# Output bias of attention: from an addition on GpSimd to matmuls of one row

**Profile.** One profiled execution on the slowest core, in us unless ns is written; L12 is line 12 of the kernel. 1 busy time (PEld: TensorE's weight loads), 2 busy tenths in 40 slices (PEclk: granted clock), 3 DMA queues, 4 the chain that ended last, 5 costly groups with the idle time before them and its releaser, 6 DMA issues.

```text
span 733.5 us, 15429 instructions
## 1 busy us (share of the span) xinstructions
PE 639.5 (87%) x5118; PEld 579.2 (79%) x5119; DVE 407.1 (55%) x1001; ACT 350.9 (48%) x626; POOL 240.4 (33%) x192
## 2 busy tenths in 40 slices
PE   2778998997989640699999999999999999999993
PEld 2546666666667440699999999999999999999993
DVE  5755887888978674345334454345363354333331
ACT  4355555557546340545436464354554454353440
POOL 2401142453455427653313222231322313132231
PEclk9999999999999765799999999999999999999997
DMA  7301323523427216373623535335335223232332
GB/s 243 95 21 36 102 80 96 159 66 105 145 68 258 82 64 215 100 204 53 161 50 44 159 44 162 54 44 155 51 87 117 50 42 49 51 44 46 44 51 22
DMA packets 74651, 68.23 MB, mean 93 GB/s; under 512 B 27648, under 2 KB 69120, under 8 KB 74624
## 3 DMA queue, kind: packets, MB, share of 16 engines
q1 hardware_dynamic: 52176, 33.99, 16.4%
q0 software_dynamic: 14576, 21.36, 15.4%
q10 hardware_dynamic: 7872, 12.58, 5.2%
HBM read 39.87 MB, written 25.02 MB: 88 GB/s over the span
## 4 chain that ended last, share of the span: by engine, by line
PE 70%; DVE 17%; issue 5%; ACT 3%; DMA 2%; POOL 1%; DVEq 1%; POOLq 0%; SPq 0%; ACTq 0%
PE ps L795 65%; PE ps L857 3%; DVE st L1286 2%; PE ps L1255 2%; DVE MX L1611 1%; DVE lg L1470 1%; DVE lg L1483 1%; DMA raw<-in_mask 1%; ACT xn L515 1%; POOL routed L1879 1%; DVE x L1643 1%; DVE lg L1485 1%; DMA routed<-pay,slot_i 1%; DVE nw L1307 1%; DVE nw L1305 1%
## 5 line engine op out<-in xcount | busy, mean ns | idle before, releaser
L795 PE MATMUL ps<-dn_r,hr_r 128*128 128x256 f32 x1728 | 222.4, 280 | 0.0
L795 PE MATMUL ps<-xet_r,up_r 128*128 128x256 f32 x1728 | 212.6, 279 | 3.0 <-DVE xet_r L1792 1.6
L795 PEld LDWEIGHTS ps<-dn_r,hr_r 128*128 128x128 f32 x1728 | 209.5, 188 | 0.0
L1969 POOL DMA_INDIRECT out_rows<-ye,meta x72 | 112.3, 1560 | 296.1 <-DVE ye L1814 275.9
L795 PEld LDWEIGHTS ps<-xet_r,up_r 128*128 128x128 f32 x1728 | 205.1, 189 | 4.8 <-issue 4.8
L1804 DVE TENSOR_TENSOR hr_r<-hf,hr_r 128x512 fp32r<-128x512 f32 x144 | 99.7, 692 | 153.7 <-ACT hf L768 153.7
L767 ACT ACTIVATE hr_r<-ps 128x512 fp32r<-128x512 f32 x144 | 86.6, 601 | 188.6 <-PE ps L795 188.6
L768 ACT ACTIVATE hf<-ps 128x512 f32<-128x512 f32 x144 | 86.1, 598 | 0.0
L1879 POOL DMA_INDIRECT routed<-pay,slot_i x56 | 54.9, 980 | 54.9 <-DVEq L1519 40.0
L1814 DVE TENSOR_SCALAR ye<-ps,meta 128x256 f32<-128x256 f32 x72 | 31.6, 480 | 57.3 <-PE ps L795 52.0
L795 PE MATMUL ps<-KD_r,qb_r 128*128 128x512 f32 x192 | 51.6, 406 | 1.7 <-issue 1.7
(11 more groups left out here) (177 smaller groups left out, 676.0 us busy)
## 6 DMA issues: line engine op xcount, KB each, us to landing
xe<-routed SPq DMA_DIRECT2D x37, 265.0 KB, 2.7
up_raw<-in_up ACTq DMA_DIRECT2D x6, 1024.0 KB, 6.1
dn_raw<-in_down ACTq DMA_DIRECT2D x6, 1024.0 KB, 8.9
xin<-in_x SPq DMA_DIRECT2D x10, 512.0 KB, 3.5
out_rows<-x SPq DMA_DIRECT2D x8, 512.0 KB, 6.4
xres<-in_x SPq DMA_DIRECT2D x7, 512.0 KB, 5.7
ctv_r<-ct_r SPq DMA_DIRECT2D x16, 128.0 KB
up_raw<-in_up SPq DMA_DIRECT2D x2, 1024.0 KB, 8.6
```

The source lines that it names most:

```text
L795: return pe.matmul(o, a, b_, start=start, stop=stop, skip_group_check=True)
L1969: pool.indirect_dma_start(out, bass.IndirectOffsetOnAxis(ap=meta[:, half, 0:1].bitcast(I32), axis=0), ye[:, half, :], None, compute_op=ALU ...
```

**Old kernel.**

| | before |
|---|---|
| time, median of 3 runs (lowest to highest) | 738.06 us (736.73 to 738.70) |
| the profiled execution: time / span | 735.35 us / 733.5 us |
| TensorE (PE) busy | 639.5 us (87%) |
| VectorE (DVE) busy | 407.1 us (55%) |
| ScalarE (ACT) busy | 350.9 us (48%) |
| GpSimd (POOL) busy | 240.4 us (33%) |
| L1871 POOL, bias added to xres, 7 times | 16.5 us, 2351 ns each |
| L1871 POOL, bias added to xn, once | 2442 ns |
| granted TensorE clock over the span | 0.949 |

**Reference program.**

```python
def reference(x, ctx, mask, g_xattn, g_ffn, ...):        # x, ctx: 8 x 512 x 256, float32
    # cross attention: 16 heads of 16; the mask hides keys, the same for every query
    a = attention(layernorm(x), ctx, ctx, mask)          # heads joined, 8 x 512 x 256
    x = x + tanh(g_xattn) * (a @ wo.T + bo)
    # 8 experts, the best 2 of each token, 1024 hidden
    h = layernorm(x)
    comb = top_2(softmax(h @ router_w + router_b))
    y = sum(comb[..., e] * (gelu(h @ up[e].T) @ down[e].T) for e in range(8))
    return x + tanh(g_ffn) * y
```

**Patch.** GpSimd's additions of the bias are gone in the short branch. Each half of the projection now begins with two matmuls of a row of ones (1x128) with the bias's row (1x512, the high part and then the low part), and its other matmuls accumulate onto them. VectorE makes the rows once at the start. The residual addition waits for the transfer of its input, where it waited for GpSimd.

```diff
--- before.py
+++ after.py
@@ -200,6 +200,8 @@
         inv_wide = sbf("inv_wide", [P, 2, QT, 8, DH])
         att = sbf("att", [P, 2, S])
         bvv = sbf("bvv", [P, D])
+        ones_row = sbf("ones_row_r", [1, P], F32R)
+        bias_row = sbf("bias_row_r", [1, 2, 2, D], F32R)
         few.close()
 
         gen = ExitStack()
@@ -1130,6 +1132,24 @@
                 pe.wait_ge(s["inv_wide"], 2 * b + m + 1)
                 turn(w, ("inv", m), lambda q: inv_wide[:, m, q, :, :].rearrange("p h d -> p (h d)"))
 
+            def few_proj(w, n, i):
+
+                pe.wait_ge(s["ot_ready"], 2 * n + 2)
+                item = ("proj", i)
+                o = take(w, item)
+                for low in range(2):
+                    mm(o, ones_row[:, :], bias_row[:, low, :, :].rearrange("p a d -> p (a d)"), low == 0, False)
+                for j in range(2):
+                    q = 2 * i + j
+                    for k in range(KD):
+                        for a, b_ in ((0, 0), (1, 0), (0, 1)):
+                            ins = mm(o[:, j * D:(j + 1) * D], OT[:, a, k, q * P:(q + 1) * P], Wr["wo"][:, b_, k, :], False, k == KD - 1 and b_ == 1)
+                give(w, item, ins)
+
+            def few_projs(w, n):
+                for i in range(2):
+                    few_proj(w, n, i)
+
             def few_prologue(w):
                 for m in range(2):
                     turn_x(w, 0, m)
@@ -1152,11 +1172,11 @@
 
                 few_shifted(w, 0)
                 few_shifted(w, 1)
-                last(("proj", 0), proj, b - 1, 0)
+                last(("proj", 0), few_proj, b - 1, 0)
                 turn_x(w, b + 1, 0)
                 rank(w, b - 2) if has(b, -2) else skip(w, [("rank",)])
                 turn_x(w, b + 1, 1)
-                last(("proj", 1), proj, b - 1, 1)
+                last(("proj", 1), few_proj, b - 1, 1)
                 few_av(w, 0)
                 project(w, ("q", 0))
                 project(w, ("q", 1))
@@ -1180,14 +1200,14 @@
             def few_last(w, w_end):
                 few_shifted(w, 0)
                 few_shifted(w, 1)
-                projs(w, B - 2)
+                few_projs(w, B - 2)
                 few_av(w, 0)
                 few_av(w, 1)
                 rank(w, B - 3, ("rank", B - 3))
                 turn_den(w)
                 spread(w, B - 1, 0)
                 spread(w, B - 1, 1)
-                projs(w_end, B - 1)
+                few_projs(w_end, B - 1)
                 turn_x2(w, B - 2, pay_last)
                 logits(w)
                 rank(w, B - 2)
@@ -1598,7 +1618,7 @@
                 assert c.n == chained["tail"], c.n
 
             STATS, NEWTON, CHOOSE, PLACE = 8, 12, 20, 6
-            few_chained = {"start": STATS + NEWTON + 2, "first": STATS + NEWTON, "second": 2 * STATS + NEWTON + CHOOSE,
+            few_chained = {"start": STATS + NEWTON + 4, "first": STATS + NEWTON, "second": 2 * STATS + NEWTON + CHOOSE,
                            "round": 2 * STATS + NEWTON + CHOOSE + PLACE}
 
             def few_low(w, b, item):
@@ -1636,7 +1656,10 @@
             def few_residual(w, n, i, from_=xres):
 
                 if i == 0:
-                    dve.wait_ge(s["xres_done"], n + 1)
+                    if from_ is xn:
+                        dve.wait_ge(s["xlast_in"], 16)
+                    else:
+                        wait_reg(dve, s["xres_in"], 16 * n + 16)
                     dve.wait_ge(s["x1_stored"], 16 * n + 16)
                 item = ("proj", i)
                 bank = wait_full(w, item)
@@ -1664,6 +1687,11 @@
                 v.tensor_copy(max_w[:, :, :].rearrange("p m n -> p (m n)"), view["max_cols"]).then_inc(s["few_ready"], 1)
                 v.tensor_scalar(den_w[:, :, :].rearrange("p m n -> p (m n)"), view["den_cols"], counted_slot[:, 0:1], None, ALU.mult).then_inc(s["few_ready"], 1)
                 dve.wait_ge(s["gbo_scaled"], 1)
+                c(v.tensor_copy(bias_row[:, 0, :, :], gbo[0:1, :].unsqueeze(1).to_broadcast([1, 2, D])))
+                c(v.tensor_copy(ones_row[:, :], onesb[0:1, :]))
+                c.wait()
+                v.tensor_tensor(bias_row[:, 1, :, :], gbo[0:1, :].unsqueeze(1).to_broadcast([1, 2, D]), bias_row[:, 0, :, :].bitcast(F32),
+                                ALU.subtract).then_inc(s["few_ready"], 1)
                 v.tensor_scalar(bvv[:, :], bv[:, :], counted_slot[:, 0:1], None, ALU.mult).then_inc(s["few_ready"], 1)
                 for m in range(2):
                     item = ("k", m)
@@ -1684,7 +1712,7 @@
                 for m in range(2):
                     for q in range(QT):
                         few_maxima(w, m, q)
-                dve.wait_ge(s["few_ready"], 3)
+                dve.wait_ge(s["few_ready"], 4)
                 few_values(w)
                 assert c.n == few_chained["start"], c.n
 
@@ -1925,20 +1953,15 @@
                     pool.indirect_dma_start(cin[:, n, :], None, t["ctx"].rearrange("b s d -> (b s) d"),
                                             bass.IndirectOffsetOnAxis(ap=ctx_i[:, n:n + 1], axis=0)).then_inc(s["ctx_in"], 16)
                 low_weights()
-                add_bias(0)
 
             def few_body(b, w):
                 if has(b, -2):
                     scatter(b - 2)
-                if has(b, -1):
-                    add_bias(b)
                 for m in range(2):
                     wait_reg(pool, s["ot_hi"], 2 * b + m + 1)
                     g_.tensor_tensor(OT[:, 1, m, :], att[:, m, :], OT[:, 0, m, :].bitcast(F32), ALU.subtract).then_inc(s["ot_ready"], 1)
 
             def few_last(w, w_end):
-                pool.wait_ge(s["xlast_in"], 16)
-                with_bias(xn)
                 scatter(B - 3)
                 scatter(B - 2, pay_last, 1)
                 scatter(B - 1)
```

**After the run.** Slower: a run takes 1.7% more time than it did.

| | before | after |
|---|---|---|
| time, median of 4 runs (lowest to highest) | 737.39 us (735.73 to 738.70) | 750.37 us (745.88 to 754.79) |
| ratio, 95% interval | | 1.0173 (1.0141 to 1.0206) |
| profiled execution: time / span | 735.35 / 733.5 us | 754.79 / 753.0 us |
| granted TensorE clock over the span | 0.949 | 0.921 |
| TensorE (PE) busy | 639.5 us | 669.5 us |

The change makes the kernel 13 us slower.

The account below looks back on a forecast made before the run. VectorE's work in program order was taken to set the pace of an attention round. Terms: -6.2 -1.6 -0.4 +1.7 +1.1 = -5.4 us, so 732.6 us, 8 times in 10 between 729 and 737.

Parts of the forecast that it names:

- GpSimd's addition holds additions of VectorE: Attention rounds 1 to 5: without the bias additions, VectorE's held addition falls from about 1.4 to 0.19 us, 6.2 us in all.
- The second hold: Attention rounds: a second VectorE addition, held 0.96 us by OT's two splits, gains some 0.4 us in four rounds, 1.6 us.
- A matmul of 512 columns costs 0.25 us: Half projections: two added matmuls each, 1 us of TensorE per round, hidden where TensorE waits for VectorE.
- The alternative that was named: Extra matmuls delay rank and second half projection, TensorE becomes last in each round: about 745 us; chance of slower 0.07.
- The last round gains 0.4 us: Last attention round: TensorE ends last there, so only 0.4 us was booked as gain.
- the last projection loses 1.7 us: Last projection, awaited by VectorE at half clock: four added matmuls of twice the columns don't hide and add 1.7 us.
- The start loses 1.1 us: Kernel start: three small VectorE operations ahead of the keys add an estimated 1.1 us.

**Why the prediction was wrong.**

The prediction was 732.6 us, faster; the kernel went from 737.4 to 750.4 us. **The main cause is TensorE's clock.** A round begins when ScalarE writes the tile MS, for which TensorE waits about 1 us. Within about 2 us of that the granted clock often falls from 2.4 GHz (1.00 in the profile) to 1.2 GHz (0.50) for 3.4 us, in the kernel before too (0.83 over the first 10 us of such a round). In three rounds of the changed kernel it stayed there for 10.2 us (0.51 or 0.52 over the first 10 us), although TensorE was busy for 9 of the 10 us, and the stretch behind the last round had a fall of 13.7 us. With the wait filled by four further matmuls, so that the clock never falls in the rounds, the changed kernel took 736.4 us, and the kernel before with the same filling 735.6 us.

That the bias matmuls of one row bring these long falls about is shown; how they do is shown in part. Without them no fall in the rounds lasted over 3.4 us. With GpSimd's additions kept and the matmuls of one row put in, two rounds had a fall of 10.2 us, and the kernel took 746.2 us. With the same matmuls of 128 rows in place of one it took 740.0 us. In a round with 128 rows whose fall began in the same place (0.40 us after MS, with one row 0.37 us) the clock came back after 6.8 us, with one row after 10.2 us, and the last 3.4 us before they part held 21 matmuls and were busy throughout in both. That the fall went on past 3.4 us is not owed to the bias matmuls of that round, the first of which began 4.2 us after the fall. It goes with the fall's place: the six falls that began 0.15 to 0.42 us after MS went on past 3.4 us, those that began at 0.45 us or later didn't. A round with a fall of 10.2 us took 30.6 us, and the next fall came only 0.08 to 0.14 us later after its MS, so three such rounds followed each other; behind the round of 29.1 us with 128 rows the next fall began 2.05 us after MS and was short. How much of the 10 us between the two forms comes from this repetition isn't shown.

Point by point:

- *GpSimd's addition holds additions of VectorE, which gains about 7.8 us in the rounds.* The hold was real and it went: the held line's median fell from 1412 to 191 ns. With the bias matmuls left out as well, the seven rounds took 185.3 us in place of 191.3 us, a gain of 6.1 us where 7.8 us were booked, and the experts began 5.6 us earlier than before, 292.2 against 297.8 us, the 1.5 us lost at the start already taken off. The Trainium skill, SBUF — State Buffer, section "SBUF: two separate sides", says that an operation of VectorE with two inputs in SBUF and a GpSimd operation that reads SBUF exclude each other for a whole instruction; the trace agrees, 1.63 us for an addition of 0.19 us that ended with GpSimd's. With the bias matmuls in and the waits filled in both kernels, 3.9 us of the gain in the rounds were left (186.0 against 189.9 us); without fillers the long falls turned it into a loss of 7.4 us.
- *The second hold, by GpSimd's split of the attention's result OT, shrinks too.* Hardly: in one round before, two additions took 0.53 and 0.98 us beside the splits, after it 0.19 and 1.11 us, so 0.2 us in a round where 0.4 us was booked.
- *A matmul of 512 columns costs 0.25 us, 1 us in a round, and hides because TensorE waits for VectorE there.* **This is the step that failed.** At full clock two of them took 0.73 us from the first start to the last end, and the second began 0.34 us after the first, so the size was somewhat low. But the step treated the clock in the rounds as given. At half clock the two took 1.05 us and the 12 matmuls of the half projection behind them 2.93 us in place of 1.69 us, VectorE waited 2.86 us for them, and TensorE ended last: rounds of 30.6 us in place of 28.6 to 28.7 us. The alternative that was named, TensorE ending last and about 745 us, had the right engine and for its cause only the matmuls' own time. That time isn't enough: with the wait filled in both kernels they took 736.4 and 735.6 us.
- *The last round gains 0.4 us, the last projection loses 1.7 us.* The stretch from the last writing of MS to VectorE's reciprocal of the denominators took 18.1 us in place of 13.7 us, at a mean clock of 0.62 in place of 0.88, so 4.4 us were lost there. In the last projection, from its first matmul to the second residual addition, 3.0 us were lost (8.1 in place of 5.1 us). The loss of 1.7 us counted the columns of four added matmuls. At half clock each two of them took 1.22 us from the first start to the last end, and VectorE got each half after 12 further matmuls in 2.93 us. Even with the waits filled in both kernels, the whole stretch from the last MS to the first rows of an expert was 2.1 us longer with the change.
- *The start loses 1.1 us.* It lost 1.6 us.

The Trainium skill, TensorE: Matmul & The Clock Gate, section "What's actually happening", says that a gate sets the clock by how busy the engine was lately. The traces agree in that the clock falls around a wait and that filling the wait keeps it up. Busy time alone doesn't account for them: in the changed kernel TensorE was busy throughout from 186.3 to 193.2 us and stayed at half clock, and a stretch as busy, with 128 rows in its two bias matmuls, was followed by full clock.

What isn't settled: with the matmuls of one row added and GpSimd's additions kept, the kernel took 746.2 us, 4 us below the full change, in runs that overlap; whether dropping the addition adds to the harm when both are there stays open. It also stays open why some rounds fall and others don't, why a fall that begins within 0.42 us of MS goes on, and what a single matmul of one row does in such a fall. With one for each half projection the kernel took 737.2 us, but its falls in the full rounds began 0.52 us after MS or later. About 2 us of the difference of the two profiled executions arose in the experts' stage, which the change doesn't touch; another 1.4 us, an estimate, comes of its first 8.8 us at half clock, where it was 6.1 us before (half of the 2.7 us between them).

**What to carry to other kernels.**

A matmul with one row occupied TensorE as long as a full one here, yet the clock came back later behind it. Where the granted clock falls at the start of a stage already, look at what stands in that stretch before adding small matmuls to it, and price the matmuls behind them at half clock as well. A short wait at that place is worth a test with filling matmuls, in the kernel before and in the changed one. A bias by matmul may be given all 128 rows, a constant of 1/128 against the bias in every partition: the kernel took 740.0 us so and 750.4 us with one row. Neither form beat GpSimd's addition (737.4 us).

**What the runs showed of the hardware.**

- Two matmuls of 1 row and 512 columns took 0.73 us at full clock and two of 128 rows 0.71 us. The Trainium skill, TensorE: Matmul & The Clock Gate, section "Why this matters for your kernels", says that a matmul of 32 rows takes as long as one of 128; one row behaves in the same way here.
- At half clock for 6.8 us and alike up to there, a round with two bias matmuls of 128 rows went back to full clock and a round with two of one row stayed at half for 3.4 us more.
- In the full rounds of the kernels without fillers, the six falls of the clock that began 0.15 to 0.42 us after the writing of MS lasted 6.8 or 10.2 us, and those that began later lasted 3.4 us.
- Four further matmuls of 128 rows in a wait of about 1 us raised the first 10 us of every round to 1.00 and made the changed kernel 14 us faster than without them. In the kernel before, which had only short falls, they were worth less than 2 us (735.6 against 737.3 us, with an interval that includes no difference).
- Leaving out a part of the computation ahead of a choice by data changed the work behind it: two more tiles of 11.6 us each, more than the effect looked for.
